# One-hot compares of two tiles made together, in a fused attention and product-key kernel

### What does this kernel compute?

```python
h = tok(x)                               # 16 patches of 768 values -> 128, + bias
h = concatenate([h, txt], axis=1)        # 32 steps x 93 positions x 128
h = h + attn(layernorm(h))               # linear attention, elu(q)+1, elu(k)+1, causal over the 32 steps,
                                         # 8 heads of 64; out = LN(h + attn_out) * gamma + beta
h = h + ffn(layernorm(h))

def ffn(hidden_states):                  # product keys
    q = layernorm(hidden_states @ Wq.T + bq) * ln_g + ln_b       # 8 heads of 64
    s0 = l2norm(q[..., :32]) @ l2norm(keys0).T                   # 64 scores a head
    s1 = l2norm(q[..., 32:]) @ l2norm(keys1).T
    sc0, ix0 = top_k(s0, 16);  sc1, ix1 = top_k(s1, 16)
    cs = sc0[..., :, None] + sc1[..., None, :]
    ci = ix0[..., :, None] + ix1[..., None, :]                   # 0 to 126
    fs, pos = top_k(cs, 16);  fi = take_along_axis(ci, pos)
    w = softmax(fs)
    inner = einsum('bsd,bshkd->bshk', hidden_states, expert_down[fi])
    return einsum('bshk,bshko->bso', gelu(inner) * w, expert_up[fi])
```

### Which lines change?

The tiles are taken in 12 pairs. `one_hot(p)` does tiles 2p and 2p+1 with one compare of 512 columns where there were two of 256, and one multiplication of 2048 elements where there were two of 1024. For that `kt`, `ohhi`, `wh` and `ohlo` hold a pair each; `kt` has no second buffer any more. The room comes from buffers that go: `hb`, `exs` and the second `gs` are updated in place or dropped, and the first weights share the room of `ohlo`. VectorE no longer adds beta to all tiles; GpSimd does it by tile (`yb`). All engines' orders are written anew, with a period of two tiles for tiles in the middle.

```diff
+PAIR = 4 * P
-        hb = sb("hb", [P, TILES, D])
-        exs = sb("exs", [P, 1024])
-        kt = sb("kt", [P, 2, 2 + SPLIT, 2 * P], BF16)
-        ohlo = sb("ohlo", [P, 2 * NGRP, LO, GRP], BF16)
-        ohhi = sb("ohhi", [P, HI, 2 * P], BF16)
-        wh = sb("wh", [P, SPLIT, HI, 2 * P], BF16)
+        kt = sb("kt", [P, 2 + SPLIT, PAIR], BF16)
+        oh_room = sb("oh_room", [P, 2 * NGRP * LO * GRP])
+        ohhi = sb("ohhi", [P, HI, PAIR], BF16)
+        wh = sb("wh", [P, SPLIT, HI, PAIR], BF16)
+        ohlo = oh_room[:].bitcast(BF16).rearrange("p (g l q) -> p g l q", l=LO, q=GRP)
-        gs = sb("gs", [P, 2, HI * P])
+        gs = sb("gs", [P, HI * P])
+        def half(t):
+            return kt[:, :, t % 2 * 2 * P:(t % 2 + 1) * 2 * P]
 ...
             def hist1(t, *prior):
-                pe.wait_ge(S["P"], t + 1)
+                pe.wait_ge(S["P"], t // 2 + 1)
 ...
             def ktA1(t):
                 act.wait_ge(S["kt1"], t + 1)
-                reuse(act, S["P"], t - 1)
+                reuse(act, S["P"], t // 2)
 ...
-            def one_hot(t):
-                dve.wait_ge(S["ktA3"], t + 1)
-                reuse(dve, S["hist2"], t)
-                reuse(dve, S["hist1"], t)
-                k = kt[:, t % 2]
+            def one_hot(p):
+                dve.wait_ge(S["ktA3"], 2 * p + 2)
+                reuse(dve, S["hist2"], 2 * p)
+                reuse(dve, S["hist1"], 2 * p)
                 for i in range(HI):
-                    last = V.tensor_scalar(ohhi[:, i, :], k[:, 0], float(LO * i), None, ALU.is_equal)
+                    last = V.tensor_scalar(ohhi[:, i, :], kt[:, 0], float(LO * i), None, ALU.is_equal)
                 last.then_inc(S["oh_hi"], 1)
-                lo = k[:, 1].rearrange("p (g q) -> p g q", q=GRP)
+                lo = kt[:, 1].rearrange("p (g q) -> p g q", q=GRP)
                 for i in range(LO):
                     V.tensor_scalar(ohlo[:, :, i, :], lo, i - MIDDLE, None, ALU.is_equal)
 ...
                 for s in range(SPLIT):
-                    last = V.tensor_tensor(wh[:, s], k[:, 2 + s:3 + s].broadcast_to([P, HI, 2 * P]), ohhi[:], ALU.mult)
+                    last = V.tensor_tensor(wh[:, s], kt[:, 2 + s:3 + s].broadcast_to([P, HI, PAIR]), ohhi[:], ALU.mult)
 ...
-            def add_beta(k, tiles):
-                n = tiles.stop - tiles.start
-                V.tensor_tensor(hb[:, tiles, :], h_all[:, tiles, :],
-                                bet[:].rearrange("p (o d) -> p o d", o=1).broadcast_to([P, n, D]),
-                                ALU.add).then_inc(S[f"hb{k}"], 1)
 ...
+            def yb(t):
+                pool.wait_ge(S["yg"], t + 1)
+                G.tensor_tensor(ygs[:], ygs[:], bet[:], ALU.add).then_inc(S["yb"], 1)
             def h2(t):
-                pool.wait_ge(S["yg"], t + 1)
-                pool.wait_ge(S[f"hb{batch(t)}"], 1)
-                G.tensor_tensor(hb[:, t, :], ygs[:], hb[:, t, :], ALU.add).then_inc(S["h2"], 1)
+                pool.wait_ge(S["yb"], t + 1)
+                G.tensor_tensor(h_all[:, t, :], ygs[:], h_all[:, t, :], ALU.add).then_inc(S["h2"], 1)
 ...
             besta(23)
-            zs(22)
 ...
             blast(23)
-            one_hot(21)
             zs(23)
             zr_(23)
-            one_hot(22)
-            one_hot(23)
+            one_hot(11)
```

More of the change, by code:

```diff
@@ new lines, in _ @@
+            qk_ps(7, "scores", 4)
+            qc_ps(5, "ot", 6)
+            var_ps(5, "sigma", 4)
+            v_ps(7, "qg", 5)
+            at_ps(7, "pos", 7)
+            norms_ps(5, "hnT", 7)
+            ot_ps(7, "v", 7)
+            attn_ps(7, "ngm", 5)
+            scores_ps(5, "at", 7)
+            hn2T_ps(6, "yn", 7)
+            kt1(2, "ktA3", 1)
+            hnT_ps(8, "hn2T", 6)
+            qc_ps(6, "ot", 7)
+            qk_ps(8, "scores", 5)
+            var_ps(6, "sigma", 5)
+            kt2(2)
@@ new lines, in _ @@
+            kt2(3)
+            hist2(1, "hs1", 1)
+            kt3(3)
+            hnT_ps(9, "hn2T", 7)
+            qk_ps(9, "scores", 6)
+            out_ps(0, "hnT", 9)
+            qc_ps(7, "ot", 8)
+            var_ps(7, "gelu", 0)
+            v_ps(9, "qg", 7)
+            inner_ps(1, "sigma", 7)
+            norms_ps(7, "outc", 0)
+            at_ps(9, "pos", 9)
+            hist1(2, "hs2", 1)
+            ot_ps(9, "v", 9)
+            attn_ps(9, "ngm", 7)
+            scores_ps(7, "at", 9)
@@ new lines, in _ @@
+            hnT_ps(13, "hn2T", 11)
+            qc_ps(11, "ot", 12)
+            qk_ps(13, "scores", 10)
+            v_ps(13, "sq", 11)
+            out_ps(4, "hnT", 13)
+            var_ps(11, "gelu", 4)
+            kt1(8, "ktA3", 7)
+            inner_ps(5, "sigma", 11)
+            at_ps(13, "pos", 13)
+            norms_ps(11, "outc", 4)
+            ot_ps(13, "v", 13)
+            kt2(8)
+            scores_ps(11, "at", 13)
+            hist1(6, "hs2", 5)
+            kt3(8)
+            attn_ps(13, "ngm", 11)
@@ new lines, in _ @@
+            hist2(6, "hs1", 6)
+            kt1(9, "ktA3", 8)
+            hn2T_ps(12, "yn", 13)
+            hnT_ps(14, "hn2T", 12)
+            qk_ps(14, "scores", 11)
+            out_ps(5, "hnT", 14)
+            kt2(9)
+            qc_ps(12, "ot", 13)
+            hist1(7, "hs2", 6)
+            var_ps(12, "gelu", 5)
+            v_ps(14, "qg", 12)
+            at_ps(14, "neg", 14)
+            norms_ps(12, "outc", 5)
+            kt3(9)
+            ot_ps(14, "v", 14)
+            for i in range(8, 12):
+                attn_ps(2 * i - 2, "ngm", 2 * i - 4)
+                inner_ps(2 * i - 10, "sigma", 2 * i - 4)
+                scores_ps(2 * i - 4, "at", 2 * i - 2)
+                hist2(2 * i - 9, "hs1", 2 * i - 9)
+                hn2T_ps(2 * i - 3, "yn", 2 * i - 2)
+                hnT_ps(2 * i - 1, "hn2T", 2 * i - 3)
+                qc_ps(2 * i - 3, "ot", 2 * i - 2)
+                qk_ps(2 * i - 1, "scores", 2 * i - 4)
+                v_ps(2 * i - 1, "sq", 2 * i - 3)
+                out_ps(2 * i - 10, "hnT", 2 * i - 1)
+                var_ps(2 * i - 3, "gelu", 2 * i - 10)
+                kt1(2 * i - 6, "ktA3", 2 * i - 7)
+                inner_ps(2 * i - 9, "sigma", 2 * i - 3)
+                at_ps(2 * i - 1, "pos", 2 * i - 1)
+                norms_ps(2 * i - 3, "outc", 2 * i - 10)
+                ot_ps(2 * i - 1, "v", 2 * i - 1)
+                kt2(2 * i - 6)
+                scores_ps(2 * i - 3, "at", 2 * i - 1)
+                hist1(2 * i - 8, "hs2", 2 * i - 9)
+                kt3(2 * i - 6)
+                attn_ps(2 * i - 1, "ngm", 2 * i - 3)
+                hist2(2 * i - 8, "hs1", 2 * i - 8)
+                kt1(2 * i - 5, "ktA3", 2 * i - 6)
+                hn2T_ps(2 * i - 2, "yn", 2 * i - 1)
+                hnT_ps(2 * i, "hn2T", 2 * i - 2)
+                qk_ps(2 * i, "scores", 2 * i - 3)
+                out_ps(2 * i - 9, "hnT", 2 * i)
+                kt2(2 * i - 5)
+                qc_ps(2 * i - 2, "ot", 2 * i - 1)
+                hist1(2 * i - 7, "hs2", 2 * i - 8)
+                var_ps(2 * i - 2, "gelu", 2 * i - 9)
+                v_ps(2 * i, "qg", 2 * i - 2)
+                at_ps(2 * i, "neg", 2 * i)
+                norms_ps(2 * i - 2, "outc", 2 * i - 9)
+                kt3(2 * i - 5)
+                ot_ps(2 * i, "v", 2 * i)
@@ new lines, in _ @@
+            ot_ps(23, "qg", 21)
+            kt2(18)
+            scores_ps(21, "at", 23)
+            attn_ps(23, "outc", 14)
+            inner_ps(16, "sigma", 21)
+            kt3(18)
+            hist2(16, "hs1", 16)
+            hist2(17, "hs2", 16)
+            kt1(19, "ktA3", 18)
+            norms_ps(21, "yn", 23)
+            hn2T_ps(22, "ngm", 21)
+            kt2(19)
+            out_ps(15, "hn2T", 22)
+            kt3(19)
+            hist1(17, "hs2", 17)
+            out_ps(16, "outc", 15)
@@ L1086, in _ @@
             sel(0)
-            neg(4)
-            pos(4)
-            exp(4)
+            sq(3)
+            es(1)
+            neg(5)
+            pos(5)
+            exp(5)
+            qg(3)
+            sigma(3)
             ktA1(0)
-            hn2(3)
+            tokc()
+            vsq(3)
+            v(5)
+            at(5)
             ctexp(1)
+            std3(4)
+            ot(5)
+            scores(3)
+            idx_f(2)
+            std2(5)
+            hn2(4)
+            yn(5)
@@ L1176, in _ @@
+            ot(6)
+            hn(7)
+            std2(6)
+            hn2(5)
+            yn(6)
+            nstd(4)
+            hn2T(5)
+            hnT(7)
+            idx_f(3)
+            ctexp(2)
+            es(2)
             neg(7)
@@ L1178, in _ @@
             exp(7)
+            sq(5)
+            qg(5)
+            sigma(5)
+            v(7)
+            vsq(5)
+            at(7)
+            hs1(0)
+            std3(6)
+            sel(2)
+            ot(7)
+            std2(7)
+            hn2(6)
+            nstd(5)
+            yn(7)
+            hn(8)
+            scores(5)
+            hn2T(6)
```

(441 more changed lines are left out.)

1635 lines of the change are left out of this document (652 added, 983 removed).

### What did one profiled run look like?

How to read it: one execution, slowest core, us unless ns; L and a number is a source line. 1 busy time by engine, 2 the same in 40 slices (tenths; PEclk the granted TensorE clock), 3 DMA queues, 4 the chain that set the end, 5 groups by cost and what they waited for, 6 DMA issues and landing times.

```text
span 763.0 us, 18278 instructions
## 1 busy us (share of the span) xinstructions
PE 576.8 (76%) x4775; PEld 456.7 (60%) x4798; DVE 664.1 (87%) x5539; ACT 537.2 (70%) x968; POOL 366.2 (48%) x492
## 2 busy tenths in 40 slices
PE   3678777778886877779878878877887877666475
PEld 3556566566665656567657657656765756545364
DVE  1207999999999987999999999999999998999951
ACT  4556577788788765797797788779779655863431
POOL 2112354375374456437446554654744635463533
PEclk9568999898788978998898889889889778896556
DMA  7200000000000000000000000000000000000000
GB/s 189 104 0 2 2 2 2 5 1 5 5 2 1 2 1 4 2 6 5 5 2 6 5 2 5 5 2 5 6 4 1 6 5 2 9 4 1 2 5 11
DMA packets 10177, 8.27 MB, mean 11 GB/s; under 512 B 2661, under 2 KB 9034, under 8 KB 9946
## 3 DMA queue, kind: packets, MB, share of 16 engines
q1 hardware_dynamic: 10074, 7.11, 3.4%
HBM read 5.58 MB, written 1.52 MB: 9 GB/s over the span
## 4 chain that ended last, share of the span: by engine, by line
PE 28%; DVE 24%; ACT 24%; issue 13%; POOL 2%; POOLq 0%; ACTq 0%; DVEq 0%
DVE top L1585 3%; DVE idx L1605 3%; PE fourth L405 3%; DVE idx L1600 3%; PE wide L342 3%; DVE ohlo L1705 3%; PE small L460 3%; DVE rest L1590 3%; PE wide L388 2%; ACT L934 2%; PE hist L439 2%; PE fifth L417 2%; PE mid L352 2%; ACT exs L855 2%; ACT L939 2%
## 5 line engine op out<-in xcount | busy, mean ns | idle before, releaser
L2128 POOL TENSOR_TENSOR qks<-exs,poss 128x1024 f32<-128x1024 f32 x24 | 57.6, 2399 | 149.9 <-DVE wh L1708 87.9
L1705 DVE TENSOR_SCALAR ohlo<-kt 128x256 bf16<-128x256 bf16 x768 | 106.4, 231 | 0.0
L1600 DVE FIND_INDEX8 idx<-top,scs 128x8 uint32<-128x64 f32 x384 | 75.6, 218 | 0.0
L1605 DVE FIND_INDEX8 idx<-top,rest 128x8 uint32<-128x64 f32 x384 | 75.6, 218 | 0.0
L1590 DVE MATCH_REPLACE8 rest<-top,scs 128x64 f32<-128x64 f32 x384 | 75.1, 206 | 0.0
L2144 POOL TENSOR_TENSOR vTs<-sigmas,qgs 128x512 f32<-128x512 f32 x24 | 30.4, 1269 | 88.8 <-ACT sigmas L903 78.1
L439 PE MATMUL hist<-wh,ohlo 128*128 128x48 bf16 x1536 | 51.7, 190 | 17.3 <-ACT hs L971 9.2
L439 PEld LDWEIGHTS hist<-wh,ohlo 128*128 128x128 bf16 x1536 | 49.7, 101 | 24.3 <-issue 11.7
L388 PE MATMUL wide<-kbd,vTs 128*128 128x256 f32 x192 | 54.3, 432 | 11.2 <-POOL vTs L2144 8.2
L2166 POOL TENSOR_TENSOR cell<-sv 128x64 f32<-128x64 f32 (+1 forms) x144 | 59.4, 449 | 5.0 <-ACT sv L929 2.2
L325 PE MATMUL wide<-hnTs,wqk 128*128 128x128 f32 x384 | 53.0, 295 | 11.5 <-ACT hnTs L841 11.5
(11 more groups left out here) (174 smaller groups left out, 1828.1 us busy)
## 6 DMA issues: line engine op xcount, KB each, us to landing
hs<-in_xT_dram SPq DMA_DIRECT2D x1, 1536.0 KB
out_dram<-out_sb SPq DMA_DIRECT2D x93, 16.0 KB, 1.5
h_all<-in_txt_dram SPq DMA_DIRECT2D x4, 240.0 KB, 3.9
wqk<-in_wqkT_dram SPq DMA_DIRECT2D x1, 512.0 KB, 3.7
wtok<-in_tok_wT_dram SPq DMA_DIRECT2D x1, 384.0 KB
h_all<-in_txt_dram SPq DMA_DIRECT2D x4, 64.0 KB, 2.1
wv<-in_wvT_dram SPq DMA_DIRECT2D x1, 256.0 KB, 4.2
fwq<-in_ffn_wq_dram SPq DMA_DIRECT2D x1, 256.0 KB, 3.4
```

The lines of the kernel that those rows point to most:

```text
L1600: last = V.max_index(idx[:, n, 0:8], top[:, n, 0:8], scs[:, n, :])
L1605: last = V.max_index(idx[:, n, 8:16], top[:, n, 8:16], rest[:, n, :])
L1705: V.tensor_scalar(ohlo[:, :, i, :], lo, i - MIDDLE, None, ALU.is_equal)
L2128: G.tensor_tensor(qks[:].rearrange("p c i -> p (c i)"), exs[:], poss[:], ALU.add).then_inc(S["qk"], 1)
```

### How fast was the old version?

| | before |
|---|---|
| median of 3 runs | 759.98 us |
| profiled execution, its own time | 764.82 us |
| profiled execution, span | 763.0 us |
| mean granted TensorE clock | 0.828 |
| VectorE (DVE) busy | 664.1 us, 87% |
| TensorE (PE) busy | 576.8 us, 76% |
| ScalarE (ACT) busy | 537.2 us, 70% |
| GpSimd (POOL) busy | 366.2 us, 48% |

### Faster or slower?

New time over old: 1.029, so slower.

The changed kernel takes 782.60 us (median of four runs, 779.60 to 787.01) against 759.84 us: 1.029 of the time before, 95% interval 1.020 to 1.038. It is slower by 23 us, where 27 us less were forecast.

The account below looks back on a forecast made before the run. The prediction took VectorE to bound the kernel: 760 - 31 (compares) - 3 (multiplications) - 5 (beta additions) + 5 (drain) + 7 (waits) = 733 us, range 717 to 751.

Parts of the forecast that it names:

- VectorE bounds the kernel: Between 60 and 660 us VectorE is busy 113 to 118 us of every 120, so almost all its work counts.
- A compare of 512 columns costs 205 ns: One-hot compares on VectorE: about 75 ns fixed, 512 columns about 205 ns; 432 take 89 us instead of about 120.
- 3 us in multiplications: One-hot multiplications on VectorE halve from 72 to 36 and drop 36 fixed parts, 3 us.
- 5 us of beta additions: The beta additions leave VectorE for GpSimd, 5 us saved; GpSimd's 24 short additions hardly matter at 48% load.
- 5 us are given back at the drain: Last pair's histograms start only after all compares; the drain over TensorE and ScalarE costs 5 us.
- 7 us to waits for the single pair buffers and a less forgiving order: Copies wait for a pair's one-hot, the one-hot for both tiles' histograms (4.9 us at longest now); 7 us taken.
- The strongest way to a slower kernel: VectorE waits 4.9 us at each of 12 pairs, 59 us against 39 saved, with drain 785 us; slower 0.07.

### Why was the prediction wrong?

The measured outcome is 22.8 us slower: VectorE's work fell by 39 us and its waiting grew by 61 us. The main cause is the new stage orders of the engines, and the second is the one block in which VectorE makes a pair's one-hot. A chain of kernels shows it. The time is the median; VectorE's busy and idle time are those of the profiled execution, the idle time also by stretch (us from the start):

| kernel | time | busy | idle | to 100 | to 390 | to 622 | behind |
|---|---|---|---|---|---|---|---|
| before | 760 | 664 | 99 | 53 | 15 | 3 | 27 |
| in-place buffers and beta on GpSimd, nothing else | 761 | 661 | 99 | 55 | 12 | 3 | 29 |
| and the new orders, one-hots still narrow and by tile | 812 | 663 | 143 | 73 | 20 | 11 | 40 |
| and both tiles' narrow one-hots in one block | 822 | 655 | 162 | 73 | 17 | 28 | 44 |
| and the compares made wide: the change | 783 | 625 | 160 | 73 | 18 | 26 | 43 |

The new orders bring 45 of the 61 us of waiting, most of it in the fill and at the end. The block brings 19 us, nearly all in the periodic middle. In the times the block shows as 10 us only, with overlapping intervals, because the kernel by tile had 8 us more VectorE work: its compares ran beside GpSimd's operations and took longer. Making the compares wide took 31 us of work away and left the waiting as it was.

The step to 812 us is that of the new orders used without the pairing they were written for, and it also brings the room that the one-hots share with the first weights. So a part of it may be misfit; it is not a proof that every order for pairs costs as much.

Point by point:

- *VectorE bounds the kernel, so its work counts almost in full.* True before (3.5 us idle of 232 in the middle). Not after: there it waits 25.5 of the same 232 us.
- *A compare of 512 columns costs 205 ns, 31 us saved in compares, 3 us in multiplications, 5 us of beta additions.* Right: 205 ns, 32 us in compares, 3.5 us in multiplications, 5.2 us of beta additions, and VectorE's busy time fell from 664.1 to 624.8 us. With the one-hots narrow again in the changed kernel the median rose by 39 us and the profiled span by 32 us, so the saving reaches the end.
- *5 us are given back at the drain, 7 us to waits for the single pair buffers and a less forgiving order.* This is the step that failed, a term mis-sized: 12 us of added waiting were forecast, and VectorE's idle time grew by 61 us, from 98.9 to 160.4 us. The forecast went by the longest wait ahead of a one-hot in the old trace, 4.9 us, and took 7 us for an order that the old trace could not show. That trace has two such waits, 8.6 us together, both behind 622 us and none in the middle.
- *The fill.* It was left out of the sum. In the first 100 us VectorE is busy 26.6 us instead of 46.6. The new order puts, on GpSimd, tile 0's residual addition behind tile 1's `qks`, and it ends at 43.8 us instead of 33.2 us; VectorE waits 12.4 us for it (1.7 us at most before) and later 17.0 us for the norms of tile 0. Every kernel with the new orders shows 26 to 28 us of work in this stretch, every kernel with the old orders 41 to 47, wide or narrow. That it is the order is thus shown; which call in it does most was read from the trace and not tried by itself.
- *The periodic middle.* 58.0 us a pair instead of 54.6, 6.4 us of them waits of VectorE. By the timeline the loop runs from the pair's block of one-hots over GpSimd's `qks`, TensorE and ScalarE back to VectorE. That the block is in the loop is shown: made 2.7 us longer by narrow compares, it made the period 3.3 us longer, and split by tile, with the same narrow compares, it brought the period down by 4.9 us. Taking away GpSimd's explicit wait for the block changed the last two periods by 0.2 us only and the time by 4 us with overlapping intervals, so that wait is not the cause. The way from `qks` to VectorE was read from one turn and not tried link by link.
- *The end.* Behind 622 us VectorE idles 43 us instead of 27, among it 9.0 us ahead of the last one-hot, which now needs the bins of both tiles 22 and 23.
- *The strongest way to a slower kernel: a wait of 4.9 us for histograms at each pair.* The sign and the size of the idle time were near (59 us feared, 61 us found; 785 us against 783), but that is luck, as the mechanism was another: in no pair of the middle is VectorE's wait before the one-hot longer than 1.2 us.

Does pairing need new orders at all? With the old orders kept and only moved as far as pairs demand, wide compares took 846 us, where ScalarE waited 9.3 us a pair for the single `kt`; with two `kt` buffers 812 us. So pairing does not fit the old orders in this form either, and the new ones are better for it (783 us) than these adaptations. Whether a better order for pairs would bring the 39 us home is open; none was found here.

Open too is the part of TensorE's clock. Its mean in the middle was 0.86 of full speed before, 0.79 after and 0.77 with narrow compares in one block, between the two levels of 1.2 and 2.4 GHz, but 0.86 again in the new order by tile. In the middle of the changed kernel the scores matmuls of 256 columns took 545 ns on average, against 392 before. TensorE is a link of the loop in the changed kernel, so a lower clock may have made the period longer. Without GpSimd's wait the mean there was 0.83, with the last two periods still 57.8 us on average; but no run held the clock and changed the rest.

### What carries over to other kernels?

Joining small instructions brought here just what their pitch, the time from start to start, says (two of 139 ns became one of 205 ns), but a fuller batch is also a longer block and a later release, and the orders of in-order engines must be made anew around it. Price the rewritten orders stage by stage, fill, periodic part and drain, and give them a wide range: waits in the old trace are no bound for them. Try the new orders first with the old small instructions, as that kernel tells what the orders alone cost. When the one full engine has waits in every period, look for the loop, and make shorter what lies in it; idle time of that engine need not be room for more work: here it took in none.

### What did the runs show of the hardware?

With GpSimd's wait for the one-hot taken away, a GpSimd addition of two 1024-column inputs took 5.91 us instead of 2.34 when it was issued while VectorE's last compare ran, 0.2 us ahead of three VectorE multiplications with two inputs in SBUF. It ended 2.2 us after them. In the four pairs of the middle it took 5.4 to 6.1 us, begun up to 0.4 us ahead of the multiplications or up to 0.3 us behind their start, and each time it ended 2.2 us after them. VectorE's multiplications were not longer for it, 3.48 us for the three as in the changed kernel.

Compares were longer, where GpSimd's operations ran beside the first of them: four compares of 512 columns took 1.16 us instead of 0.90, and four of 256 columns, in the kernel with one-hots by tile, 1.22 us instead of 0.63. ScalarE and TensorE showed no change beside `qks`: `sigmas` 0.78 us and a group of eight expert matmuls 1.16 us, as in the changed kernel.
